# The within-chunk stage of a multi-mode delta-rule attention layer, rewritten around pairs of units and a transposed rotation

## What was changed

The logarithms of decay, strength and norms are no longer applied to the turned forms. `token_scalars` makes the running sum of the decays with a triangular matrix on TensorE, scales the values by the key norm, keeps the reciprocal query norm for `after_attention`, and stores the cosine and sine tables twice as wide. In `within_chunks` the weights carry the swapped, sign-changed halves, so a projection gives q or k in transposed form directly for two units at once; rotation is two multiplies of 1,024 elements a partition on VectorE and one add on GpSimd. The decay of a unit is one matmul with a 64-row table, one exponential and two multiplies on the products. Only the form to be inverted is turned, it is solved in the buffer it was copied to, and turned back in four pieces. Keys are turned to natural layout with accumulating matmuls by the identity. The diff, cut to its core:

```diff
 # token_scalars
+                    pe.matmul(p_v[0:HM, own], v[:, t, 0, :], tri[:, :], start=True, stop=True)
+                    act.activation(t_out[p][:, :, :, :], row.unsqueeze(2).broadcast_to([P, 2 * HP, 2, HALF]), ACT.Sin).then_inc(sines[p], 1)
+                ve.tensor_tensor(by_head(x_v[:, t, :]), by_head(p_e[:, :]), e_v[:, t, :].unsqueeze(2).broadcast_to([P, H, DK]),
+                                 ALU.mult).then_inc(xv_scaled, 1)
 # within_chunks, TensorE
-                pe.matmul(p_q[:, :], rep, wq[:, :], start=True, stop=True)
-                pe.matmul(p_k[:, :], rep, wk[:, :], start=True, stop=True).then_inc(projected[p], 1)
+            def project(slot, q):
+                weights = w_q if q else w_k
+                rhs = x_r[:, bass.ds(slot, 1), :, :].rearrange("p o b t -> p (o b t)")
+                for x in range(2):
+                    for h in range(H):
+                        last = pe.matmul(p_x[x][:, h, :, :].rearrange("p b t -> p (b t)"),
+                                         weights[:, x, h, :, :].rearrange("p i d -> p (i d)"), rhs, start=True, stop=True)
+                last.then_inc(q_projected if q else k_projected, 1)
+            def project_k(n, slot, first=False):
...
+                for u in range(2):
+                    wait(q_multiplied[u], n)
+                project(slot, False)
+            def project_q(n, grp, slot):
+                wait(first_loaded, grp * 16 + 16)
+                for u in range(2):
+                    wait(k_multiplied[u], n + 1)
+                project(slot, True)
+            def exponents(n, u):
+                wait(d_loaded[u], n * 32 + 32)
+                wait(damped[1 - u], n + u)
+                pe.matmul(p_d[:, :, :].rearrange("p c t -> p (c t)"), d_col[u][:, :], d_row[u][:, :], start=True, stop=True).then_inc(d_done[u], 1)
+            def turn_keys(n, u):
+                wait(k_multiplied[u], n + 1)
+                for half in range(2):
+                    if half:
+                        wait(k_copied[u], n * 2 + 1)
+                    else:
+                        wait(k_copied[1 - u], (n + u) * 2)
+                    for i in range(4):
+                        for x in range(2):
+                            last = pe.matmul(p_t[:, P * i:P * i + P], part[u][x][:, half * 4 + i, :, :].rearrange("p l t -> p (l t)"),
+                                             ident[:, :], start=x == 0, stop=x == 1)
+                    last.then_inc(k_turned[u], 1)
+            def pair(grp, r, chain, more=True):
+                n = grp * PAIRS + r
+                exponents(n, 0)
+                project_q(n, grp, r)
+                exponents(n, 1)
+                turn_keys(n, 0)
+                turn_keys(n, 1)
+                multiply(n, 0)
+                if more:
+                    project_k(n + 1, r + 1)
+                multiply(n, 1)
+                if chain:
+                    turn_t(grp - 1, r)
+            def group(grp, chain, more=True):
+                with pe.Fori(0, PAIRS if more else PAIRS - 1) as r:
+                    pair(grp, r, chain)
...
+                if more:
+                    turn_tables(grp + 1)
+                    wait(k_tab_copied, grp * 4 + 8)
+                turn_a(grp)
+                wait(a_copied, grp * A_BANKS + A_BANKS)
+                turn_scalars(grp)
+                wait(g_copied, grp * 2 + 2)
 # within_chunks, GpSimd: was rotate() of the queries, six instructions a unit
+                po.tensor_tensor(kq_t[u][:, :, :, x, :].rearrange("p h l t -> p (h l) t"), flat(part[u][0]), flat(part[u][1]),
+                                 ALU.add).then_inc(done[u], 1)
 # within_chunks, VectorE
-                ve.tensor_tensor(ea[:, :, :, :], ep[:, :, :, :], by_t(sx[:, 1, :, :]), ALU.add).then_inc(exponents, 1)
-                ve.tensor_tensor(ep[:, :, :, :], ep[:, :, :, :], by_t(sx[:, 3, :, :]), ALU.add).then_inc(exponents, 1)
-                ve.tensor_tensor(raw[:, 0, :, :, :], raw[:, 0, :, :, :], ea[:, :, :, :], ALU.mult).then_inc(a_ready, 1)
-                ve.tensor_tensor(raw[:, 1, :, :, :], raw[:, 1, :, :, :], ep[:, :, :, :], ALU.mult).then_inc(queries_ready, 1)
+            def rotate(u, table, done):
+                for x in range(2):
+                    last = ve.tensor_tensor(part[u][x][:, :, :, :], p_x[x][:, :, u, :].unsqueeze(2).broadcast_to([P, H, LO, C]),
+                                            table[:, x, :, :, :], ALU.mult)
+                last.then_inc(done[u], 1)
+            def rotate_queries(n):
+                ve.wait_ge(q_projected, n + 1)
+                for u in range(2):
+                    ve.wait_ge(k_turned[u], n * 2 + 2)
+                    ve.wait_ge(k_summed[u], n + 1)
+                    rotate(u, q_tab, q_multiplied)
+            def apply_damping(n, b, u):
+                ve.wait_ge(products[u], n + 1)
+                ve.wait_ge(damped[u], n + 1)
+                own = damp[u][:, :, :].rearrange("p (h i) t -> p i h t", i=HI)
+                ve.tensor_tensor(a_form[:, HP * b:HP * b + HP, :].rearrange("p (h i) t -> p i h t", i=HI),
+                                 p_kk[:, :, :, 0, :], own, ALU.mult).then_inc(a_ready[u], 1)
+                ve.wait_ge(p_stored[u], n * 16)
+                ve.tensor_tensor(p_form[u][:, :, :].rearrange("p (h i) t -> p i h t", i=HI),
+                                 p_kk[:, :, :, 1, :], own, ALU.mult).then_inc(p_ready[u], 1)
+            def group(grp, chain, more=True):
+                for r in range(PAIRS):
+                    n = grp * PAIRS + r
+                    rotate_keys(n)
+                    if r == 0:
+                        if chain:
+                            start_triangle(grp - 1)
+                    if chain:
+                        solve(grp - 1, SLICES[3 * r])
...
+                    rotate_queries(n)
+                    if chain:
+                        solve(grp - 1, SLICES[3 * r + 1])
...
+                    apply_damping(n, r * 2, 0)
...
+                    if chain:
+                        solve(grp - 1, SLICES[3 * r + 2])
+                    apply_damping(n, r * 2 + 1, 1)
+                if more:
+                    scale_tables(grp + 1)
 # after_attention
+                ve.tensor_tensor(by_head(og[p]), by_head(o_in[p]), own_nq.unsqueeze(2).broadcast_to([P, H, DK]),
+                                 ALU.mult).then_inc(normed[p], 1)
```

More of the change, by code:

```diff
@@ L175, in store_scalars, with group @@
                 sp.wait_ge(v_copied, b + 1)
-                for k in range(4):
-                    sp.dma_start(s["scal"][k, b], v_t[HM * (k % 2):HM * (k % 2) + HM, k // 2, :]).then_inc(v_stored, 16)
+                for k in range(2):
+                    sp.dma_start(s["scal"][k, b], v_t[HM * k:HM * k + HM, :]).then_inc(v_stored, 16)
             def store_values(i):
-                sp.wait_ge(xv_copied, i * Q + Q)
+                sp.wait_ge(xv_scaled, i * Q + Q)
                 sp.dma_start(s["vd"][bass.ds(i * T, T), :].rearrange("(q p) x -> p q x", p=P), x_v[:, :, :]).then_inc(xv_stored, 16)
-            def group(i, before, after):
+            def group(i, parity, before, after):
                 if after:
@@ L243, in _ @@
             groups(pe, group)
+            for t in range(Q):
+                make_values(B - 1, 1, t)
             turn_scalars(B - 1)
@@ L388, in _ @@
             values(B - 1, setup + (B - 1) * VALUES)
+            for t in range(Q):
+                scale_values(B - 1, t)
         @block.gpsimd
@@ L439, in two @@
             return [sem(name + "0"), sem(name + "1")]
+        GROUPS, PAIRS = NG * NCH, GB // 2
         ident, own_bh, pick = sb("ident", [P, P]), sb("own_bh", [P, P // HI]), sb("pick", [P, P])
[L442 to L447, removed]
@@ L505, in within_chunks @@
-        solved_after = [sum(len(rows) for rows in SLICE_ROWS[:k + 1]) for k in range(GB)]
-        def grouped(eng, turn, chain_slice, last=None, tail=None):
-            for k in range(GB):
-                turn(0, k, first=k == 0)
-            with eng.Fori(1, GROUPS) as grp:
-                for k in range(GB):
-                    turn(grp, k, chain=lambda: chain_slice(grp - 1, k))
-                    if tail and k == 0:
-                        tail(grp - 1)
-            if last:
-                last()
-            for k in range(GB):
-                chain_slice(GROUPS - 1, k)
-                if tail and k == 0:
-                    tail(GROUPS - 1)
+        w_in = sb("w_in", [P, 2, H, DK])
@@ new lines, in within_chunks @@
+        w_k, w_q = (sb(n, [P, 2, H, HI, DK]) for n in ("w_k", "w_q"))
+        mode_w = sb("mode_w", [P, H, LO])
+        tab = sb("tab", [P, 2, H, HI, DK])
+        k_tab, q_tab = (sb(n, [P, 2, H, LO, C]) for n in ("k_tab", "q_tab"))
+        x_r = sb("x_r", [P, PAIRS + 1, 2, C])
+        d_col = [sb(f"d_col{u}", [2 * DK // 2, P]) for u in range(2)]
+        d_row = [sb(f"d_row{u}", [2 * DK // 2, HP * C]) for u in range(2)]
```

(180 more changed lines are left out.)

713 lines of the change are left out of this document (286 added, 427 removed).

## The computation

```python
# B, T, D = 16, 512, 128; heads H = 8, modes M = 8, DK = DV = 64
q, k, v = x @ Wq, x @ Wk, x @ Wv                       # (B, T, H, 64)
beta, tg = sigmoid(x @ Wbeta), sigmoid(x @ Wtg)        # (B, T, H, M)
qr = l2norm(rotary(q, cos, sin)) * DK ** -0.5          # angles differ by head and mode
kr = l2norm(rotary(k, cos, sin))
g  = log(clip(tg * exp(-softplus(log_decay)), 1e-6))
def step(S, inp):                                      # over the T positions
    S = S * exp(g_t)
    dv = (v_t - k_t @ S) * beta_t
    S = S + outer(k_t, dv)
    return S, q_t @ S
o = einsum('tmbhv,hm->bthv', ys, softmax(mode_logits))
x = layernorm(x + (o * sigmoid(x @ Wg)) @ Wo)
x = layernorm(x + mixture_of_experts(x))
```

## Baseline

| | before |
|---|---|
| time, median of 3 runs | 9321.0 us (9315.39 to 9330.05) |
| profiled execution, its own time | 9323.72 us |
| span of the profile | 9321.9 us |
| mean granted TensorE clock | 0.797 of full speed |
| TensorE matmul busy | 5546.8 us (60%) |
| TensorE weight load busy | 4293.9 us (46%) |
| VectorE busy | 7190.3 us (77%) |
| ScalarE busy | 2898.7 us (31%) |
| GpSimd busy | 4881.2 us (52%) |

### One profiled run, no edit

How to read it: one execution, slowest core, us unless ns; L and a number is a source line. 1 busy time by engine, 2 the same in 40 slices (tenths; PEclk the granted TensorE clock), 3 DMA queues, 4 the chain that set the end, 5 groups by cost and what they waited for, 6 DMA issues and landing times. The chain is left out here.

```text
span 9321.9 us, 395978 instructions
## 1 busy us (share of the span) xinstructions
PE 5546.8 (60%) x159637; PEld 4293.9 (46%) x159637; DVE 7190.3 (77%) x8670; ACT 2898.7 (31%) x5296; POOL 4881.2 (52%) x2994
## 2 busy tenths in 40 slices
PE   6554445544545444545544554888888888886380
PEld 3233333333333333333333333777777777774250
DVE  5488989888888888888888896777777777772533
ACT  5534343333434334343343432111111111113120
POOL 4355555555555555555555552555555555550446
PEclk9777676776767667676676766999999999999595
DMA  3333333333333333333333333777777777773010
GB/s 93 130 106 112 105 122 111 115 111 112 118 104 121 111 110 116 107 118 109 117 111 106 121 110 116 228 228 227 226 229 227 227 228 226 228 228 109 17 38 25
DMA packets 934577, 1282.19 MB, mean 138 GB/s; under 512 B 379300, under 2 KB 566080, under 8 KB 901360
## 3 DMA queue, kind: packets, MB, share of 16 engines
q1 hardware_dynamic: 806128, 842.34, 31.0%
q10 hardware_dynamic: 119808, 429.97, 12.0%
q0 software_dynamic: 8192, 2.75, 0.1%
HBM read 671.44 MB, written 617.22 MB: 138 GB/s over the span
## 5 line engine op out<-in xcount | busy, mean ns | idle before, releaser
L764 POOL TENSOR_TENSOR wc_q_rot<-wc_q_s,wc_tab 128x512 f32<-128x512 f32 x512 | 938.7, 1833 | 2338.2 <-ACT wc_q_s L678 2322.9
L607 PE MATMUL wc_p_t<-wc_ident,wc_k_rot 128*128 128x128 f32 x2048 | 466.5, 403 | 1781.4 <-DVE wc_k_rot L770 1781.4
L1198 POOL TENSOR_TENSOR ac_state<-ac_state,ac_decay 128x1024 f32<-128x1024 f32 x512 | 989.2, 1932 | 823.2 <-PE ac_p_h L1064 823.2
L607 PEld LDWEIGHTS wc_p_t<-wc_ident,wc_k_rot 128*128 128x128 f32 x2048 | 368.5, 208 | 1825.3 <-DVE wc_k_rot L770 1825.3
L786 DVE TENSOR_TENSOR wc_ea<-wc_ea,wc_s_tmp 128x120 f32<-128x120 f32 (+14 forms) x960 | 1119.7, 1166 | 33.1
L782 DVE TENSOR_TENSOR wc_s_tmp<-wc_raw,wc_ea 128x120 f32<-128x120 f32 (+14 forms) x960 | 1074.4, 1119 | 27.6
L770 POOL TENSOR_TENSOR wc_q_rot<-wc_q_rot,wc_q_tmp 128x512 f32<-128x512 f32 x512 | 1049.6, 2070 | 20.1
L1064 PE MATMUL ac_p_h<-ac_state,ac_kq_in 64*64 64x64 f32 x32768 | 746.4, 225 | 410.8 <-DVE ac_rest L1225 303.5
L1160 ACT ACTIVATE ac_u<-ac_p_u 128x256 f32<-128x256 f32 x1024 | 392.5, 383 | 1788.8 <-PE ac_p_u L1081 1786.5
L1220 DVE TENSOR_TENSOR ac_p_h<-ac_p_h,ac_g_in 128x512 f32<-128x512 f32 x1024 | 716.4, 700 | 275.4 <-PE ac_p_h L1064 208.5
L766 POOL TENSOR_TENSOR wc_q_tmp<-wc_q_s,wc_tab 128x512 f32<-128x512 f32 x512 | 908.6, 1775 | 0.0
(11 more groups left out here) (240 smaller groups left out, 11186.1 us busy)
## 6 DMA issues: line engine op xcount, KB each, us to landing
qd<-wc_kq_t ACTq DMA_DIRECT2D x256, 1024.0 KB, 4.6
ac_kq_in<-qd SPq DMA_DIRECT2D x1024, 256.0 KB, 3.9
kd<-wc_k_rot ACTq DMA_DIRECT2D x256, 512.0 KB, 2.6
ac_k_in<-kd SPq DMA_DIRECT2D x256, 512.0 KB, 4.2
od<-wc_solved SPq DMA_DIRECT2D x256, 256.0 KB, 2.5
td<-wc_solved SPq DMA_DIRECT2D x1024, 64.0 KB, 2.1
ac_t_in<-td SPq DMA_DIRECT2D x1024, 64.0 KB, 2.9
ac_p_in<-od SPq DMA_DIRECT2D x256, 256.0 KB, 3.9
```

The source lines that it names most:

```text
L607: last = pe.transpose(p_t[h // 4][:, P * (h % 4):P * (h % 4) + P], k_rot[p][:, h, :, :, :].rearrange("p i x f -> p (i x f)"), ident[:, :])
L764: own.did(eng.tensor_tensor(dst[:, :, :, x, :], src[:, :, x, :].unsqueeze(2).broadcast_to([P, H, HI, HALF]), tab[:, 0, :, :, :], ALU.mult))
L1198: po.tensor_tensor(part, part, decay[p][:, heads, :].rearrange("p h l -> p l h").unsqueeze(3) .broadcast_to([P, LO, 2 * HQ, DK]), ALU.mult ...
```

## Forecast, written ahead of the run

VectorE bounded the within-chunk stage; afterwards the engines would alternate, 166 to 176 us a group against 165 over 32 groups, plus some 40 us for tables: +70 to +400 us, predicting 9,480 us, range 8,950 to 9,900.

## On the chip

The kernel now needs 7.9% more time.

| | before | after |
|---|---|---|
| time, median | 9323.4 us (4 runs, 9315.39 to 9330.05) | 10064.1 us (4 runs, 10053.45 to 10066.85) |
| ratio to before | | 1.0793, 95% interval 1.0774 to 1.0811 |
| span of the profile | 9321.9 us | 10063.5 us |
| mean granted TensorE clock | 0.797 | 0.756 |
| TensorE matmul busy | 5546.8 us (60%) | 7383.1 us (73%) |

The kernel became slower by 741 us, although VectorE, ScalarE and GpSimd all have less to do. By the first load of each stage in the two timelines, the within-chunk stage runs from 395.8 to 5748.4 us before and from 439.6 to 6504.1 us after: 5,353 and 6,065 us, 167.3 and 189.5 us for each of 32 groups. So 712 us of the loss lie in this stage; what comes ahead of it, with the doubled tables, takes 44 us more, and what comes behind takes 14 us less.

What follows compares the result with a forecast made beforehand.

Steps and rivals of the forecast that it cites:

- the relay: Within-chunk stage, each pair: key rotation, query projection, key turning, query rotation in turn; 26.5 to 29 us, VectorE idle a third.
- what comes ahead of the stage: Before the within-chunk stage: tables twice as large add some 40 us.
- the sizes in the sum: Within-chunk stage: 4 x (26.5 to 29 + 2.9) + 37 + about 11 us, 166 to 176 us a group.
- TensorE's steps in the relay: Each pair: projection 3.4 to 6.4 us, exponents 1, turning 10 to 13, three hand-overs; done 24 to 27 us in.
- the solve: VectorE, within-chunk stage: 69 us a group falls to perhaps 56 with GpSimd half as busy; 37 us follow the query rotation.
- the end of a group: Within-chunk stage, after a group's four pairs: turning of tables and forms takes about 11 us.
- the damping: Within-chunk stage, last in each pair: multiplies of the products by the decays, 2.9 us.
- the way in which it could end faster: Within-chunk stage: TensorE keeps its higher clock, turning hides behind the solve; 145 us a group, some 8,750 us; faster 0.34.

## Afterwards

### Why the prediction was right in direction and too small in size

**The main cause.** In each pair of units VectorE rotates the keys, TensorE projects the queries and turns the rotated keys (64 instructions), and VectorE rotates the queries. Keys and queries are rotated into the same buffers, so VectorE may not rotate the queries before TensorE has turned the keys. It stands still there for 1,975 us of the span; in the pair shown 3.5 of 17.1 us would be there for the query projection alone, so that some 1,500 us are left to the wait for the turning (an estimate from that one pair). With buffers of their own for the queries and nothing else changed the kernel took 8938.3 us, 1,126 us less than the changed kernel's 10,064.1 and 4.1% less than before. The change did take work off the bounding engine (VectorE busy 870 to 623 us in 1,000), and then turned more than all of the gain into a wait.

The 1,126 us hold a share of TensorE's clock, since the granted clock in the stage rose with the wait gone, from 0.65 to 0.81; the query projection stayed at 7.0 us in the mean even so (369.7/53 from 2,000 to 4,000 us). Two comparisons show about what the wait is worth at a more equal clock. A kernel that keeps it, at a clock of 0.84, took 592 us more than the one with separate buffers, its added products included. In a variant whose turning reads a copied sum of the keys, taking the wait away and nothing else brought 9251.8 us down to 8588.0 us, 664 us, with the clock at 0.55 and then 0.65.

**Right: the relay.** The prediction named the order rotate keys, project queries, turn keys, rotate queries, and that VectorE would idle for a third of the time. VectorE was idle for 377 us in 1,000.

**Right: what comes ahead of the stage.** Forecast some 40 us for the doubled tables, measured 44 us for all that comes ahead (the stage began at 439.6 in place of 395.8 us). No run takes the tables alone.

**The step that failed: the sizes in the sum.** The forecast was 166 to 176 us a group; measured were 189.5. Three terms were too small: TensorE's steps in the relay, the solve and the end of a group.

**Mis-sized: TensorE's steps in the relay.** The prediction had the query projection at 3.4 to 6.4 us and the exponents (the product that makes a unit's decays) at 1 us. They took 7.1 and 2.07 us in the pair shown (over the whole stage 905.8/128 = 7.1 us for the projection), which is their time at the 1.2 GHz level. The turning took 14.0 us with the three hand-overs of its one bank to ScalarE's copies, inside the forecast of 10 to 13 plus 3.6. With the second rotation this relay took 30.3 us from its start (3,001.35 to 3,031.66 us) where 26.5 to 29 were put in. The four relays of the group from 2,202.7 us on took 30.3, 30.3, 28.3 and 28.1 us, 29.3 in the mean (the third without 5.3 us that are counted below, at the end of a group). So this term adds 1 to 11 us a group. The forecast mixed the two levels: the 8 instructions in 1.57 us behind its turning are at the lower level (8 such weight loads take 0.86 us at the higher one, in the kernel with separate buffers), the 1.02 us for two instructions, which fits its exponents, at the higher.

The low clock is the second cause of the loss. In the stage it was 0.71 before and 0.65 after, although TensorE was busier (732 against 491 us in 1,000). Five useless products a pair put into TensorE's gaps raised it to 0.84 and the kernel took 9530.8 us, 533 us less. The Trainium skill, page "TensorE: Matmul & The Clock Gate", part 1, says that the lower state is the default and that activity releases it. The run with added products agrees, and so do the 16-instruction turning bursts at 3.75 and 2.02 us in one pair.

**Mis-sized: the solve.** The prediction had it fall from 69 to 56 us a group, because GpSimd has less to do. It took (1,258 + 863)/32 = 66 us. GpSimd's adds, now 2.6 us each, fall on the solve: at 3,031.74 us GpSimd began an add of 2.82 us, and a subtraction that VectorE began at 3,032.38 took 2.82 us where its neighbour of the same 600 elements, begun before the add, took 0.77. Two thirds of the solve lie behind the query rotation, which makes 44 us where 37 were put in, 7 us a group. The Trainium skill, page "SBUF — State Buffer", section "Who interferes with whom", says that a VectorE instruction with two SBUF inputs contends with a GpSimd instruction that reads SBUF, and that the later one is blocked until the first ends; these two rows agree. No run moved those adds away, so that they are why the solve stayed long is a reading of the trace and not shown by experiment. It is not the main cause: with separate buffers, and with nearly the same solve (1,258 + 886 us) and the same adds, the loss was gone.

**Mis-sized: the end of a group.** Forecast 11 us for the turning of tables and forms. From the last damping (the multiplies of the products by the decays) at 3,042.8 us to the next key rotation at 3,053.3 went 10.5 us, and the query projection then began 10.2 us after that rotation where 4.9 is usual, behind the turning of the forms: 15.8 us in all. With this the sum closes: 4 x (29.3 + 2.7) + 44 + 16 is 188 us a group, measured 189.5. Of the 14 to 24 us a group by which the forecast fell short, 1 to 11 are the relay's, 7 the solve's and 5 the end's, less 1 for the damping; 1 to 2 us stay open. In 32 groups the shortfall is 430 to 750 us, and the measured time lies 584 us above the forecast.

**Wrong: the way in which it could end faster.** It was said that a busier TensorE would keep the higher clock and hide the turning behind the solve, with 8,750 us in all; the stated range began at 8,950 and left this outcome out. Busy time rose and the clock fell. And the turning had nothing to hide behind: with VectorE's order and the shared buffers, only the first of three slices of the solve in a pair stands before the query rotation, and in the pair shown it had ended (3,009.9 us) before the turning began (3,015.3 us). The other two wait behind it. With the wait removed and the keys turned by transposes of their sum, the kernel took 8588.0 us, 7.9% less than before: that is the faster outcome, and it needed another buffer.

### What to carry to other kernels

When work is taken from the engine that bounds a stage, draw the new order of one iteration across all engines and ask at each wait whether it is for data or only for a buffer; a wait for a buffer in the middle of a relay can cost more than the work saved. Price TensorE's steps in such a relay at both clock levels, each from rows that are known to be at that level, and put the lower one into the sum: in this kernel the query projection took 7.1 us, where it took 4.3 in the pair with added products. Work that may hide a wait has to stand ahead of it in the program's order.

### What the runs showed of the hardware

More work made the kernel faster: with 632 added products of 512 columns (five in a pair, three in each of the first group's four pairs) the time fell from 10,064.1 to 9530.8 us, while no wait was removed and the granted clock in the stage rose from 0.65 to 0.84. And the clock did not follow TensorE's share of busy time: 0.71 at 491 us in 1,000 (before), 0.65 at 732 (after), 0.55 at 749 (keys turned by transposes of their sum), 0.81 at 782 (separate buffers), 0.84 at 799 (added products). Busy time is itself longer at the lower clock, so it says little on how much work there is.
